# Dense rows handled behind the first moments, the ones written by ScalarE, the second bias added by TensorE in the last tile

**Profile.** The page is one execution under the profiler, slowest core; times in us unless marked ns, Lnnn a source line. Parts: engine busy times, 40 slices in busy tenths (PEclk is TensorE's granted clock), DMA queues, the critical chain, the costliest instruction groups (busy, mean ns, idle before and its releaser), DMA issues.

```text
span 256.8 us, 6236 instructions
## 1 busy us (share of the span) xinstructions
PE 251.2 (98%) x2535; PEld 244.4 (95%) x2535; DVE 209.9 (82%) x430; ACT 170.9 (67%) x388; POOL 159.4 (62%) x168
## 2 busy tenths in 40 slices
PE   7999999999999999999999999999999999999995
PEld 7799999999999999999999999999999999999994
DVE  5887899999997999799989997899879996950101
ACT  5476629978767496749674967496749674976402
POOL 4778977777777777777777777777777760000000
PEclk9869999999999999999999999999999999999999
DMA  7681000013610240024112411241015111000000
GB/s 206 205 207 24 10 10 15 15 15 68 128 15 16 45 68 13 15 44 72 14 15 41 73 16 13 40 76 15 15 34 81 13 16 17 14 0 3 13 15 1
DMA packets 17916, 11.04 MB, mean 43 GB/s; under 512 B 6166, under 2 KB 17360, under 8 KB 17760
## 3 DMA queue, kind: packets, MB, share of 16 engines
q1 hardware_dynamic: 11728, 7.95, 11.4%
q0 software_dynamic: 5120, 2.63, 10.0%
q10 hardware_dynamic: 1040, 0.07, 0.3%
HBM read 9.95 MB, written 0.68 MB: 41 GB/s over the span
## 4 chain that ended last, share of the span: by engine, by line
PE 81%; ACT 16%; issue 1%; DVE 0%; POOL 0%; POOLq 0%; DVEq 0%
PE ring L739 36%; PE z_bank L773 11%; ACT block_e L880 10%; PE h_bank L811 6%; PE hot_p L722 5%; ACT block_e L887 4%; PE ring L703 4%; PE ring L798 3%; PE ring L800 3%; PE z_bank L650 3%; PE ring L765 2%; PE ring L722 1%; PE ring L692 1%; PE ring L786 1%; PE ring L669 1%
## 5 line engine op out<-in xcount | busy, mean ns | idle before, releaser
L364 POOL DMA_INDIRECT rows_e<-in_tbl_dram,ids_all x160 | 158.5, 991 | 51.0 <-issue 48.5
L739 PEld LDWEIGHTS ring<-block_e,pairs 128*80 128x80 f32 (+1 forms) x1024 | 95.8, 172 | 1.8 <-ACT block_e L887 1.4
L739 PE MATMUL ring<-block_e,pairs 128*80 128x44 f32 (+1 forms) x1024 | 96.8, 260 | 0.4 <-ACT early L897 0.2
L568 DVE TENSOR_TENSOR pairs<-emb_p,emb_t 128x512 f32<-128x512 f32 (+1 forms) x48 | 63.5, 1355 | 0.3
L773 PE MATMUL z_bank<-early,cubic_w 128*128 128x128 f32 x496 | 57.1, 276 | 0.0
L773 PEld LDWEIGHTS z_bank<-early,cubic_w 128*128 128x128 f32 x496 | 56.1, 192 | 0.1
L897 ACT ACTIVATE early<-ring 128x432 f32<-128x432 f32 x64 | 33.7, 530 | 15.4 <-PE ring L739 14.4
L880 ACT ACTIVATE block_e<-emb_t 32x256 f32<-32x256 f32 x64 | 42.1, 659 | 1.4
L529 DVE TENSOR_SCALAR cin<-cin,row_f 125x768 bf16<-125x768 f32 (+1 forms) x60 | 32.4, 625 | 0.2
L903 ACT ACTIVATE early<-ring 64x160 f32<-64x160 f32 x64 | 19.0, 296 | 17.9 <-PE ring L739 17.5
L568 DVE TENSOR_TENSOR pairs<-hot_p,emb_t 128x800 f32<-128x800 f32 (+1 forms) x32 | 28.2, 932 | 0.3
(11 more groups left out here) (113 smaller groups left out, 280.1 us busy)
## 6 DMA issues: line engine op xcount, KB each, us to landing
rows_e<-in_tbl_dram,ids_all POOLq DMA_INDIRECT x160, 2.4
cin<-gram_rows SPq DMA_DIRECT2D x6, 375.0 KB
cubic_w<-in_L_rec_W_dram SPq DMA_DIRECT2D x1, 1664.0 KB, 7.8
wt<-in_W_top_dram SPq DMA_DIRECT2D x2, 512.0 KB
parts<-in_tbl_dram SPq DMA_DIRECT2D x6, 125.0 KB
gram_rows<-early SPq DMA_DIRECT2D x8, 80.0 KB
gram<-gram_rows SPq DMA_DIRECT2D x8, 56.0 KB
early<-in_L_rec_W_dram SPq DMA_DIRECT2D x1, 338.0 KB, 3.5
```

The lines of the kernel that those rows point to most:

```text
L364: nc.gpsimd.indirect_dma_start(out=rows_e[:, k % 2, f * K:(f + 1) * K], out_offset=None, in_=tables[f], in_offset=bass.IndirectOffsetOnAxi ...
L568: nc.vector.tensor_tensor(dst, in0, in1, ALU.mult).then_inc(pairs_ready, 1)
L739: mm = nc.tensor.matmul(bank[0:rows, to:to + Q * cols], pairs[:, u, b, r0:r0 + rows], view(block_flat[u], b * Q * QS + f0, [QS, Q], [1, co ...
```

**Starting point.**

| what | value |
|---|---|
| median of 3 runs (lowest, highest) | 257.75 us (256.77, 260.81) |
| the profiled execution: own time, span | 258.64 us, 256.8 us |
| TensorE busy; mean granted clock | 98% of the span; 0.986 |
| VectorE, ScalarE, GpSimd busy | 82%, 67%, 62% |
| weights of the second product (L313): issued; to landing | 2.31 us; 7.8 us |
| a gather: from issue to landing, median | 2.4 us |
| tile 1 on VectorE (timeline): first transpose; last pairs of the first half end | 58.65 us; 68.67 us |
| tile 1 on TensorE (chain): first half of the moments, its length | 69.98 us, 5.84 us |
| layer 1 of tile 0 starts; second half of tile 1 starts | 75.82 us; 78.17 us |
| first half of the moments of tiles 3 and 4 starts | 121.56 us; 147.54 us |

**Reference program.**

```python
# 1024 samples, 26 tables of 32 columns, 16 dense columns
def cin_layer(x_prev, x0, W, b):
    return jnp.einsum('bik,bjk,hij->bhk', x_prev, x0, W) + b[None, :, None]
e  = stack([tbl_f[ids[:, f]] for f in range(26)], axis=1)   # (1024, 26, 32)
x1 = cin_layer(e,  e, W1, b1)                               # 128 maps
x2 = cin_layer(x1, e, W2, b2)                               # 128 maps
z  = concatenate([x1, x2], axis=1).sum(-1)                  # z1, z2
h  = concatenate([z, dense_ctx], axis=1)                    # (1024, 272)
h  = maximum(h @ W_top1 + b_top1, 0)                        # layer 1, 512 wide
h  = maximum(h @ W_top2 + b_top2, 0)                        # layer 2, 256 wide
y  = h @ W_top3
```

**Patch.** The product that repeats the dense weights, the transposes of the dense rows and their drains move from the setup to a place behind tile 0's moments; their operands move from the activations' and the weights' buffers to free columns of `odd`. The VectorE steps on the dense weights move into tile 1, ScalarE's two casts of them behind the drains of tile 1's first half. The ones in the blocks are written by ScalarE for both pairs of blocks, one zeroing of a block and VectorE's clearing of unused cells come earlier. One of two later warm-ups of TensorE is dropped (2 products) and the other goes from 12 products to 6. In the last tile z1 is summed in a bank of its own, ScalarE copies z2 once z2 is complete, and TensorE puts the second bias into the bank of layer 2, where VectorE added it before; the other tiles keep that addition.

```diff
-        w_dense = acts[0:DC].rearrange("p c b -> p (c b)")[:, 0:N1]
-        w_repeat = acts[0:DC].rearrange("p c b -> p (c b)")[:, N1:N1 + DR]
+        w_dense = odd[0:DC, free_at + TILES * DR:free_at + TILES * DR + N1]
+        w_repeat = odd[0:DC, free_at + TILES * DR + N1:free_at + TILES * DR + N1 + DR]
+        dense_cols = odd[:, free_at:free_at + TILES * DR].bitcast(BF16)
...
+        def z1_of(k):
+            return emb_p[:, 0:P] if k == TILES - 1 else z1_bank[:, 0:P]
...
-        F_DENSE = F_SPREAD + -(-2 * NX // 4)
-        F_W2T = F_DENSE + 4
+        F_W2T = F_SPREAD + -(-2 * NX // 4)
...
-        F_T1 = F_M0 + 2 * HALF + 1
+        F_DENSE = F_M0 + 2 * HALF
+        F_T1 = F_DENSE + 5
...
-        WARM_UP = (8, 4, 2, 12)
+        WARM_UP = (8, 4, 6)
...
# SyncE: spread_ids(k + 2) now ahead of the load of wt2
# GpSimd
+            nc.gpsimd.memset(ones_col[:], 1.0).then_inc(one_ready, 1)
# VectorE: cells_unused() now ahead of the wait for the biases
-            def ones(tile):
...
+            def ones_row(u, n):
+                nc.vector.memset(view(pairs_flat[u], R_ONE, [RS, n * UB]), 1.0).then_inc(init_ready, 1)
...
-                    dve.wait_ge(drained, F_DENSE)
+                    dve.wait_ge(drained, F_W2T)
...
-                nc.vector.tensor_tensor(h2, h2, bias2[:], ALU.add).then_inc(h2_biased, 1)
-                dve.wait_ge(h2_biased, k + 1)
+                if k < TILES - 1:
+                    nc.vector.tensor_tensor(h2, h2, bias2[:], ALU.add).then_inc(h2_biased, 1)
+                    dve.wait_ge(h2_biased, k + 1)
...
                 products_t(k, 0)
+                if k == 1:
+                    dense_weights_left()
+                    dve.wait_ge(ring_full, F_DENSE + 4)
+                    ones_row(3, 1)
                 products_au(k, 1)
...
             one_hot(0)
-            ones(0)
-            cells_unused()
+            ones_row(0, 2)
             split_tables()
             fold_weights()
             make_tile(0)
             one_hot(1)
-            dense_weights_left()
             dve.wait_ge(hot_ready, 2 * N_HOT)
-            ones(1)
+            ones_row(2, 1)
# TensorE
-            pe.wait_ge(w_dense_in, 16)      # the product and the transposes of the dense part
...
-            warm_up(WARM_UP[2])
...
+            def dense_inputs():
+                pe.wait_ge(w_dense_in, 16)
+                pe.wait_ge(w_ready, 3)
+                nc.tensor.matmul(h2_bank[0:DR, 0:N1], w_repeat, w_dense, start=True, stop=True).then_inc(w_repeated, 1)
+                pe.wait_ge(dense_parts, N_DENSE)
+                for n in range(4):
+                    bank = ring_bank(F_DENSE + n)
+                    for i in range(4):
+                        c, k = n // 2, n % 2 * 4 + i
+                        mm = nc.tensor.matmul(bank[0:DR, i * P:(i + 1) * P],
+                                              view(dense_cols, (2 * k + c) * DR, [1, DR]),
+                                              upper_half(ident[:], (1, P)), start=True, stop=True)
+                    mm.then_inc(ring_full, 1)
...
+                if k == TILES - 1:
+                    mm.then_inc(z2_full, 1)
+                    pe.wait_ge(pairs_ready, TILES * MADE)
+                z1 = z1_of(k)
...
             moments(0, 0)
             moments(0, 1)
+            dense_inputs()
             pick_rows(1)
             sums(0)
-            warm_up(WARM_UP[3], ring_bank(F_T1)[:, 0:P])
+            warm_up(WARM_UP[2], ring_bank(F_T1)[:, 0:P])
...
+            pe.wait_ge(y_ready, TILES - 1)
+            nc.tensor.matmul(h2_bank[:, 0:N2], view(ones_col[0:1], 0, [0, P]), bias2[0:1, :], start=True, stop=False)
             layer1(TILES - 1)
# ScalarE
+            def ones(tile):
+                act.wait_ge(odd_zeroed if tile else zeroed, UNITS // 2)
+                act.wait_ge(one_ready, 1)
+                blocks = block_e[:, 2 * tile:2 * tile + 2].rearrange("p u b q f -> p (u b q f)")
+                for q in range(Q):
+                    lanes = slice(q * K, (q + 1) * K)
+                    nc.scalar.activation(view(blocks[lanes], q * QS, [Q * QS, 2 * UB], [QS - 1, 2]),
+                                         view(ones_col[lanes], 0, [0, 2 * UB], [0, 2]), ACT.Copy).then_inc(ones_ready, 1)
...
             drain(F_IDS, ids_t[:], NX * TILES, P)
+            zero_blocks(3)
...
-            zero_blocks(3)
+            ones(0)
+            ones(1)
...
             def sums(k):
+                if k == TILES - 1:
+                    act.wait_ge(z2_full, 1)
+                else:
+                    act.wait_ge(z_full, k + 1)
+                nc.scalar.activation(z_sb[:, 1, :], z2_bank[:, 0:P], ACT.Identity, bias=bias_z[:]).then_inc(z_ready, 1)
                 act.wait_ge(z_full, k + 1)
-                nc.scalar.activation(z_sb[:, 1, :], z2_bank[:, 0:P], ACT.Identity, bias=bias_z[:]).then_inc(z_ready, 1)
-                nc.scalar.activation(z_sb[:, 0, :], z1_bank[:, 0:P], ACT.Copy).then_inc(z_ready, 1)
+                nc.scalar.activation(z_sb[:, 0, :], z1_of(k), ACT.Copy).then_inc(z_ready, 1)
...
             moments(0, 1)
+            act.wait_ge(w_repeated, 1)
+            nc.scalar.activation(w_words[0], h2_bank[0:DR, 0:N1], ACT.Copy).then_inc(w_copied, 1)
+            for n in range(4):
+                drain(F_DENSE + n, dense_t[:, n // 2, n % 2 * 4 * P:(n % 2 + 1) * 4 * P], DR, 4 * P)
             last_pick(1)
...
                 moments(k, 0)
+                if k == 1:
+                    act.wait_ge(w_left, 3)
+                    for g in range(2):
+                        nc.scalar.activation(dense_w[:, g, :], upper_half(w_words[1 + 2 * g], (1, N1)),
+                                             ACT.Copy).then_inc(w_parts, 1)
                 layer1(k - 1)
```

More of the change, by code:

```diff
@@ L117, in build_tower @@
         parts = sb("parts", [XP, PARTS, N_CHUNKS * K])
+        ones_col = sb("ones_col", [P, 1])
         row_i = sb("row_i", [XP, CH + MORE], I32)
@@ L127, in build_tower @@
         w1_at = UNITS // 2 * UB * RS - RW - G0 - G1
+        free_at = 2 * NX * P + HOTS // 2
         w1_sym, gw_rows = odd[:, w1_at:w1_at + RW], odd[:, w1_at + RW:w1_at + RW + G0 + G1]
@@ L152, in build_tower @@
         assert TILES * DC <= P
-        w_dense = acts[0:DC].rearrange("p c b -> p (c b)")[:, 0:N1]
-        w_repeat = acts[0:DC].rearrange("p c b -> p (c b)")[:, N1:N1 + DR]
+        w_dense = odd[0:DC, free_at + TILES * DR:free_at + TILES * DR + N1]
+        w_repeat = odd[0:DC, free_at + TILES * DR + N1:free_at + TILES * DR + N1 + DR]
+        dense_cols = odd[:, free_at:free_at + TILES * DR].bitcast(BF16)
+        assert free_at + TILES * DR + N1 + DR <= w1_at and free_at >= UB * RS
         wt2_flat = wt2[:].rearrange("p c n -> p (c n)")
@@ L160, in build_tower @@
         w_words += [cin[0:DR, i * N1:(i + 1) * N1] for i in range(4, 6)]
-        assert 2 * DR <= X_AU - X_T and TILES <= GT and 2 * N1 <= C1 * N2 and 2 * NX * P <= 4 * N1 and 6 * N1 <= (TILES - 2) * NX * P
+        assert 2 * N1 <= C1 * N2 and 2 * NX * P <= 4 * N1 and 6 * N1 <= (TILES - 2) * NX * P
         y_sb = sb("y_sb", [P, TILES])
@@ L181, in build_tower @@
         HIGH = 1
-        cin_halves = cin.bitcast(BF16)
         def upper_half(words, *dims):
@@ L212, in build_tower @@
         ident0, ident_ready, row_ready = sem("ident0"), sem("ident_ready"), sem("row_ready")
+        one_ready = sem("one_ready")
         zeroed, init_ready = sem("zeroed"), sem("init_ready")
+        ones_ready = sem("ones_ready")
         w1_ready, gw_ready, bias_ready = sem("w1_ready"), sem("gw_ready"), sem("bias_ready")
@@ L220, in build_tower @@
         h2_biased, y_ready = sem("h2_biased"), sem("y_ready")
+        z2_full = sem("z2_full")
         w_repeated, y_full = sem("w_repeated"), sem("y_full")
@@ L274, in build_tower @@
         DIAG = 3 * Q
-        N_INIT = Q + 1
         N_CONSTS = 1 + len(RUNS)
@@ L336, in _ @@
                 sp.dma_start(gram[N_AU:G1, 1, :], rows[G0:GT * T0, :]).then_inc(gram_in, 16)
+                if k + 2 < TILES:
+                    spread_ids(sp, k + 2, ids_rest[:, k * NX * P:(k + 1) * NX * P])
                 if k == 0:
@@ L340, in _ @@
                     sp.dma_start(wt2[:], w_top2.rearrange("(c p) n -> p c n", p=P)).then_inc(wt2_in, 16)
-                if k + 2 < TILES:
-                    spread_ids(sp, k + 2, ids_rest[:, k * NX * P:(k + 1) * NX * P])
             sp.wait_ge(y_copied, 1)
@@ L380, in dense_rows_parts @@
                 left = [dense_rest[:, i * P:i * P + TILES * DC] for i in range(2)]
-                at, step = (T0 * RW + R1) * 2, RW * 2
+                at, step = 0, 2 * DR
                 dve.wait_ge(dense_in, 16)
-                nc.vector.memset(view(cin_halves, at + 9 * DC, [step, TILES], [1, DC]), 0.0).then_inc(dense_parts, 1)
+                nc.vector.memset(view(dense_cols, at + 9 * DC, [step, TILES], [1, DC]), 0.0).then_inc(dense_parts, 1)
```

(40 more changed lines are left out.)

**Predicted.** TensorE, never resting from about 70 us, was the bound, so only tile 1's second-half start and the end counted: 257.75 - 0.1 - 0.4 = 257.2 us, taken as 257.0 with part of the front's gain surviving; range 255.2 to 258.4.

**After the run.** The kernel now needs 0.94% more time.

| | before | changed |
|---|---|---|
| median of 20 runs (lowest, highest) | 258.62 us (256.77, 263.12) | 261.36 us (258.52, 265.50) |
| ratio to before, 95% interval | | 1.0094 (1.0065 to 1.0123) |
| span of the profiled execution | 256.8 us | 259.2 us |
| TensorE busy, mean granted clock | 98%, 0.986 | 96%, 0.986 |

The kernel became 0.9% slower, 2.4 us by the ratio. The two medians lie 2.7 us apart; the ratio is taken from undisturbed runs alone. The two profiled executions differ by 2.4 us, so the traces can be set side by side.

What follows compares the result with a forecast made beforehand.

Steps and rivals of the forecast that it cites:

- The chance of 0.94 for a change within 2%: Whole kernel: within 2% of before 0.94; faster by over 2% 0.04, slower by over 2% 0.02.
- The setup gives 3.3 us up to the end of tile 0's moments: Front of TensorE's path: work moved out, second product's weights landing near 10.3 us; 3.3 us gained by tile 0's moments' end.
- 4.26 us of work gone: Front of the kernel: 1.44, 1.86 and 0.96 us of work leave TensorE's path.
- The gathers and the dense products leave tile 1's start at 67.4 us: Tile 1's first moments: gathered rows at best 1.3 us earlier, so start at 67.4 instead of 69.98 us.
- 1.5 forecast: Behind tile 0's moments: dense products wait for ring banks that ScalarE drains; about 1.5 us lost.
- 1.34 returned by the shorter warm-up: TensorE before tile 1: the shorter warm-up returns 1.34 us of the dense products' loss.
- ScalarE's casts make layer 1 wait 2.5 us: Layer 1 of tile 0: waits some 2.5 us for drains 1.3 us behind TensorE plus two casts of 0.6 us.
- With 5.84 us of moments and 2.35 of layer 1 the second half starts at 78.1 us: Tile 1's second half: 67.4 + 5.84 + 2.5 + 2.35 = 78.1 us, as before (78.17).
- the slower side: Tile 1: gathers hold it where it was and the 2.5 us cast wait adds fully, 259.9 us; no chance of its own.
- The end gains 0.4 us: Last tile: second bias leaves VectorE (0.44 us), its TensorE product (0.44) hidden by the z2 copy; 0.4 us gained.
- the two starts that the forecast names: Tile period on TensorE: first moments at 121.56 and 147.54 us, from which it claimed 25.96 us a tile.

**Why the prediction was wrong.**

The forecast was 257.0 us, slightly faster, with 258.4 as the upper end. Measured were 261.36 us and a ratio of 1.0094, slower by about 2.4 us. The chance of 0.94 for a change within 2% was borne out, the direction and the range were not.

**Main cause.** The change has ScalarE cast the dense weights behind its drains of tile 1's first half, and that makes TensorE wait 2.50 us for the casts, between the first half of tile 1's moments and layer 1 of tile 0. In the profiled execution its granted clock falls from 1.00 to 0.50 in that gap, and the work behind runs at half speed: layer 1 4.66 us instead of 2.35, the next moments 6.42 instead of 5.84. With the gap kept busy by 11 spare products the wait ended at the same moment, and the work behind it was done 2.74 us earlier in the trace; its four runs (median 260.28 us, ratio to before 1.0155, 1.0027 to 1.0282) were too few and too spread to show this in the whole time. With the casts put ahead of ScalarE's drains the kernel took 256.18 us, 1.3% less than the changed one. With the late casts alone put into the kernel before it took 262.94 us, 2.0% more (1.5 to 2.5%), which is more than the 2.5 us of the gap alone. The 20 runs of the changed kernel agree: four with a mean clock of 1.000 took 258.52 to 260.46 us, four at 0.986, the traced one among them, 261.00 to 262.80. So the clock is not lost in every execution.

Now the steps of the forecast, one by one.

**The setup gives 3.3 us up to the end of tile 0's moments.** About right, 3.66 were measured (57.48 to 53.82 us). The forecast's own terms, 4.26 us of work gone and 0.28 of waiting for the weights, make 3.98; why it took 3.3 it doesn't say. In the kernel before the moved work ran at a clock of 0.50 to 0.62 between 10 and 16 us; in the changed kernel's trace the clock stayed at 1.00 there, and TensorE was up to 5.9 us ahead for a while and lost a part to waits for VectorE and ScalarE. A part of the gain belongs to the execution and not to the change. The kernel before with only the late casts and 11 spare products added has the same setup, and in its trace the clock was back at 0.95 between 14 and 16 us, where the kernel before read 0.50:

```profile
14.00:16.00 2.00, 2.00 (x12) 2.00 (x11) 2.00 (x5) 0.71 (x2) 1.39 (x3) 0.50 0.93 277
...
14.00:16.00 2.00, 2.00 (x18) 2.00 (x18) 2.00 (x4) 1.30 (x4) 1.39 (x3) 0.95 0.90 277
```

(The first row is the kernel before, the second the one with the late casts and the fill.) It reached tile 1's moments at 68.56 us, where the same kernel without the fill, which comes later, reached them at 69.95 and the kernel before at 69.98. So 1.4 us of the changed kernel's 2.94 at that place can come from the clock of the execution compared with.

**The gathers and the dense products leave tile 1's start at 67.4 us.** The time came out, 67.04, 2.94 us earlier than before, but not for the reason given, and that is luck. The forecast let the gathers set it, with the pairs at best 1.3 us earlier. They came 2.46 us earlier, at 66.21, and set nothing. TensorE's own work did: 3.66 us gained in the setup, 2.05 lost to the dense products (1.5 forecast), 1.34 returned by the shorter warm-up. The forecast's terms for that path, 3.3, 1.5 and 1.34, would have given 66.8.

**ScalarE's casts make layer 1 wait 2.5 us.** Right, 2.50, and in its parts: the drains ended 1.3 us behind TensorE and the two casts took 1.16.

**With 5.84 us of moments and 2.35 of layer 1 the second half starts at 78.1 us.** This is the step that failed: it started at 80.05. The 2.35 us were read from a stretch without a gap, at a clock of 1.00, and put behind a gap. So the term that was mis-sized is layer 1 behind the gap, 4.66 us instead of 2.35, and the moments behind it, 6.42 instead of 5.84, had no term at all. The trace of the kernel before already showed that the clock can fall and what that costs: it was 0.50 from 12 to 16 us, and the 16 bf16 products that took 1.04 us in the changed kernel took 1.86 there. What made it fall at that place, where TensorE is counted as busy, was not tried. The same step named no rival for it; the slower side was built from the wait of 2.5 us alone, which gave 259.9 us.

The Trainium skill has this as a rule in TensorE: Matmul & The Clock Gate, section Part 1: The HAM clock gate (the "warmup" mystery): the half clock of 1.2 GHz is what an idle TensorE gets, and 2.4 GHz comes back only after a stretch of activity. The trace agrees: 0.50 behind the gap, 1.00 with the gap filled.

**The end gains 0.4 us.** Mis-sized, 0.14. The bias addition left VectorE (0.44 and an issue). But its product took 0.62 us on TensorE, not 0.44, and the z2 copy hid neither it nor the dense products, as it had ended at 251.34 us, ahead of them both: the first product on z2 came 1.06 us after the z1 sums instead of 0.53. From there to layer 2 it took 2.01 us instead of 2.19, with its first pair of products at 0.28 us instead of 0.46; that the earlier z1 copy did this is argued, not shown.

**Sum.** -2.94 at tile 1's start, +2.50 gap, +2.31 and +0.58 clock, -0.14 end: +2.3 us, against 2.4 between the spans. The forecast had -2.6, +2.5 and -0.4. This sum compares two executions; in both, the clock was low somewhere. (A tile takes 25.98 us by the two starts that the forecast names, not 25.96; nothing hangs on it.)

**What to carry to other kernels.**

A gap on a TensorE that otherwise never rests can be paid twice: its length, and the time of the next group of products taken at half clock. Here 2.50 us cost 5.2 in the trace of the changed kernel, and 4.3 in that of the kernel before with the late casts alone. When work is moved behind a stage, check who else must finish first in that stage, and put the small producer (two casts, 1.16 us) ahead of the long drain it would queue behind: that took 1.3% off the changed kernel. If it can't be moved, spare products in the gap kept the clock: in the traces they gave back 2.74 us in the changed kernel and 1.62 with the late casts alone, but four runs of each were too few to show it in the whole time. And look at the clock of a trace before you take a gain from it, since it can be the execution's.

**What the runs showed of the hardware.**

- The fall is quick. In the changed kernel the clock reads 0.78 over the 2.50 us of the gap itself and 0.50 in the 4.6 us behind it. With the late casts alone, in a gap of the same length, it reads 1.00 in the gap, 0.58 in the 4.1 us behind and 1.00 again after that, and the loss was 1.6 us instead of 2.7. So the same gap doesn't always cost the same. Each is one execution, and whether the kernel or the execution makes the difference is open.
- Four of the 20 runs of the changed kernel had a mean clock of 1.000, and took 258.52 to 260.46 us; the four at 0.986 took 261.00 to 262.80, the six at 0.992 or 0.993 259.45 to 261.69. By the traced clocks (0.78 over 2.5 us, 0.50 over 4.6, 0.91 over 6.5) one fall takes an estimated 3.4 us of full clock out of the span, 1.3%, which is what 0.986 lacks to 1. The runs at 1.000 thus had no such fall; the execution with the gap filled, also at 1.000, took 258.34 us. Only one of the 20 was traced, so where the clock fell in the others isn't known. The kernel before differs by execution too: of ten runs, five at 1.000 took 256.77 to 258.65 us and three at 0.985 258.37 to 258.64.
- TensorE lost its clock behind an idle of 2.3 us ahead of tile 0's moments as well: the moments took 15.2 us (13.2 in the changed kernel's profile), with the clock at 0.50 between 44 and 50 us. That was one execution of the kernel with the casts first.
- A product with a stationary operand of a single row cost no less than a full one at this place: 0.62 us in the chain for 256 columns in two records, where one of 128 rows takes 0.44 in layer 2.
- The load of 512 KB at 127 GB/s beside layer 1 hardly slowed it (2.50 us with the clock at 1.00, 2.35 in the kernel before without the load).
